# A message-passing kernel on Trainium2: the first node phase moved into the last 93 tiles of the first edge pass

## The chip, the cores and the metric

The kernel runs on one core of one Trainium2 chip (trn2). The metric is the device time of one execution in microseconds (us), less being better. The engines are TensorE (PE, its weight loads PEld), VectorE (DVE), ScalarE (ACT), GpSimd (POOL) and SyncE (SP). SP, ACT and POOL also issue DMAs.

## The reference, cut to what matters

The graph has 12,500 nodes with 64 features and 212,500 edges sorted by destination, each node having at least one edge (its self-loop). Four graph layers follow one another; only the first and the seam to the second matter here:

```python
h = maximum(layernorm(x), 0)
# layer 0
msg = h[src] + (edge_attr_64 @ We_w + We_b)
agg = segment_sum(msg, dst)
u   = (1 + eps) * h + agg
x   = x + relu(u @ W1 + b1) @ W2 + b2
# between the layers
h = maximum(layernorm(x), 0)
# layer 1 reads, per edge, h[src] @ Wa and h[dst] @ Wb
```

## The kernel before, in words

**Node data.** The 12,500 nodes are 98 chunks of 128; seven chunks make a *turn*, so there are 14 turns (`NLOOP`), each with 896 columns (`NC`) of the feature-major tile `agg` and 448 columns (`NF`) of the node-major tiles `x_nm` and `h_nm`.

**The first pass (PL0).** Edges are taken in tiles of 128: 1661 real tiles and 3 of padding, 104 iterations (`NIT`) of 16 (`U`). For each tile GpSimd issues an indirect DMA (`pool_gathers`, L307) that gathers 128 rows of `table[0]` by the index tile `idxw`, which SP fills each half iteration (L314). DVE makes a 0/1 matrix `S` that tells which of 128 consecutive nodes an edge belongs to (`dve_s`, L350). PE multiplies the edge attributes and then the gathered rows by `S` into a PSUM slot, two products that become four matmul instructions because the data is f32 (L1396, a helper line of all matmuls). DVE adds the slot to a 128-column window of `agg` (`dve_add`, L359). Every eight tiles PE also computes the edge terms of layer 1 (16 instructions, 17 rows of input), ACT copies them out of PSUM (`store_terms`, L820) and SP stores them (`terms_out`, L573). SP loads the attributes (`attributes_in`, L566 and L568). Engines meet in a barrier at the end.

**The first node phase (`loop_b`).** After that barrier PE forms a combined weight `wz`, and each turn then goes through these steps, skewed over four turns by `skewed`: PE `Z` (wz times 896 columns of agg, bank 2), ACT `zT` (ReLU), POOL sets agg's columns to zero (L735) and adds b2 to x (L736), PE `O` (seven products with W2, bank 4), DVE adds it to x (L1200), DVE and ACT form the layer norm (sum, centred, squared on ACT, sumsq, var, std on ACT, rstd, normed: L1035 to L1050), POOL interleaves the chunks into two halves (L742, L743), PE `HT` (transposes in pairs, L1453 and L1454), ACT `hT`, PE `TAB` (seven products with the two weights of layer 1), ACT `tab`, and SP stores two tables of the turn (L610 and L611) and waits for them to land. ACT's steps all have line L794. A `Stage` counts the steps of an engine in one semaphore. A barrier ends the phase.

**The second pass (PL1)** gathers from the table that the phase stored, so that none of its gathers may start before the last store has landed.

**Why the order matters.** Destinations are sorted, but a tile's window start is known only at run time. `tiles_before(k)` gives the tile count after which turn k's nodes are surely complete, whatever the graph. For turn 0 it is 1570 of 1661, and it rises by seven a turn. Later layers already interleave a node phase with the end of a pass: `late_slots` runs, for each slot k, the tiles up to `slot_at(k)` and then `body(k)`, in the program order of each engine. In these *late slots* the gathers go by `late_gathers` (L292), the sums lie in banks 6 and 7 in groups of four (`late_slot`), and DVE adds a group only once all four tiles are summed (`late_adds`, L1166).

```python
def tiles_before(k, ahead=0):
    return min(-(-(NC * (k + 1) + E - N) // P) - ahead, -(-E // P) - ahead)
```

## Time and profile before

| | us |
|---|---|
| median of the runs (12951.9 to 12969.99) | 12952.0 |
| the profiled execution's own time | 12948.92 |
| its span | 12947.1 |
| first pass, first to last gather | 82.7 to 2182.8 |
| first node phase with both barriers, to the first gather of PL1 | 2187.9 to 2340.8 |

| engine | busy in the span |
|---|---|
| PE | 8703.5 us (67%) |
| DVE | 6471.9 us (50%) |
| ACT | 1249.7 us (10%) |
| POOL | 9481.5 us (73%) |

A gather is busy for 0.94 us and is followed by 0.30 us of issue, so POOL at 76% is POOL without a pause. The granted PE clock is given as a share of full speed: 0.50 is the lower of its two levels (1.2 GHz) and 1.00 the upper (2.4 GHz); a value between is a mixture over time.

### The profile page before, as it was taken

The numbers are of one execution on the slowest core, as the hardware profiler recorded it, in microseconds if no ns is written. First come the engines' busy times: TensorE is split into PE (matmuls) and PEld (weight loads), VectorE is DVE, ScalarE is ACT, GpSimd is POOL, SyncE is SP. The second block draws the span as 40 slices with busy tenths as digits, with TensorE's granted clock in tenths as the row PEclk, the third lists the DMA queues.
The fourth block names the chain that finished last, engine by engine and source line by source line (L and its number), as shares of the span: only waits on it lengthen the run. The fifth ranks groups of instructions, "written<-read, shape, count | busy, mean of one in ns | idle before, by whom it ended". The sixth has DMA issues, their size and how long they took to land. (4 is left out here: it accounts for less than half of the span.)

```text
span 12947.1 us, 264726 instructions
## 1 busy us (share of the span) xinstructions
PE 8703.5 (67%) x35955; PEld 5867.0 (45%) x35955; DVE 6471.9 (50%) x21931; ACT 1249.7 (10%) x2364; POOL 9481.5 (73%) x10009
## 2 busy tenths in 40 slices
PE   6888888777777777777775555556666666555555
PEld 5666666555555545455552222225444444222222
DVE  4444443555555666666664444445444445444444
ACT  1000001333333310000010000001000001000000
POOL 5777776677777667777766777776777776777777
PEclk6555555555555555555555555556555556555555
DMA  4333332444444311111111111112222221111111
GB/s 101 85 86 86 86 86 70 96 105 104 105 105 105 74 37 40 39 40 40 40 34 29 29 29 29 29 29 61 56 56 56 56 56 53 29 29 29 29 29 37
DMA packets 946658, 749.95 MB, mean 58 GB/s; under 512 B 646152, under 2 KB 661354, under 8 KB 945243
## 3 DMA queue, kind: packets, MB, share of 16 engines
q0 software_dynamic: 314592, 375.63, 12.8%
q1 hardware_dynamic: 612176, 361.38, 10.3%
q14 instruction: 1129, 9.25, 0.2%
q10 hardware_dynamic: 18732, 3.22, 0.1%
q8 instruction: 29, 0.48, 0.0%
HBM read 649.93 MB, written 84.39 MB: 57 GB/s over the span
## 5 line engine op out<-in xcount | busy, mean ns | idle before, releaser
L1396 PE MATMUL PS<-arena 128*64 128x128 f32 (+2 forms) x23278 | 6058.0, 431 | 3735.7 <-DVE agg L359 1757.3
L1396 PEld LDWEIGHTS PS<-arena 128*64 128x64 f32 (+2 forms) x23278 | 3641.4, 223 | 5926.4 <-issue 2871.7
L307 POOL DMA_INDIRECT arena<-table,idxw x4992 | 4741.2, 950 | 1631.8 <-issue 1428.6
L276 POOL DMA_INDIRECT arena<-table,idxw x4608 | 4347.7, 944 | 1472.1 <-issue 1324.8
L359 DVE TENSOR_TENSOR agg<-PS,agg 64x128 f32 (+2 forms) x9600 | 2738.3, 285 | 4786.3 <-PE PS L1396 4351.5
L350 DVE TENSOR_SCALAR arena<-PS,rel 128x128 f32<-128x128 f32 x7976 | 2593.0, 338 | 10.0 <-issue 9.4
L1396 PE MATMUL PS<-W,arena 17*128 17x64 f32 (+4 forms) x4308 | 888.3, 405 | 29.3 <-DMA arena<-ef_in 13.4
L1396 PEld LDWEIGHTS PS<-W,arena 17*128 17x128 f32 (+3 forms) x4308 | 841.5, 310 | 124.8 <-issue 115.5
L1312 DVE TENSOR_TENSOR_SCAN arena<-arena,PS 64x512 f32<-64x512 bf16 x416 | 529.0, 1272 | 583.5 <-PE PS L1577 580.0
L1396 PE MATMUL PS<-big 128*128 128x64 f32 x3328 | 768.1, 412 | 14.0 <-DMA big<-dst_term 11.3
L1396 PEld LDWEIGHTS PS<-big 128*128 128x128 f32 x3328 | 740.7, 327 | 63.3 <-issue 54.6
L1577 PE MATMUL PS<-W,arena 128*64 128x128 f32 x1664 | 516.0, 411 | 260.9 <-DMA arena<-table,idxw 257.7
L1577 PEld LDWEIGHTS PS<-W,arena 128*64 128x64 f32 x1664 | 201.9, 146 | 588.4 <-issue 574.0
L1241 DVE TENSOR_TENSOR arena<-arena 128x256 f32<-128x256 f32 x416 | 181.6, 437 | 514.9 <-DMA arena<-table,idxw 490.1
L794 ACT ACTIVATE h_nm<-h_nm 128x896 f32<-128x896 f32 x28 | 26.4, 943 | 3876.4 <-DVE h_nm L1354 3869.7
L350 DVE TENSOR_SCALAR arena<-W,rel_end 128x128 f32<-128x128 f32 x1672 | 365.1, 297 | 0.2 <-DVE arena L1301 0.2
L926 ACT ACTIVATE arena<-PS 128x256 f32<-128x256 f32 x416 | 159.3, 383 | 1942.4 <-PE PS L1584 1942.4
L820 ACT ACTIVATE arena<-PS 128x512 f32<-128x512 f32 x208 | 124.2, 597 | 1979.7 <-PE PS L1396 1979.7
L871 ACT ACTIVATE arena<-arena 128x256 f32<-128x256 f32 x416 | 173.3, 417 | 1389.5 <-DVE arena L1241 1389.5
L862 ACT ACTIVATE big<-big,W 128x512 f32<-128x512 bf16 x416 | 293.5, 705 | 7.0 <-DMA big<-relative 6.9
L1584 PE MATMUL PS<-W,arena 64*128 64x64 f32 x1664 | 280.6, 321 | 1.9
L292 POOL DMA_INDIRECT arena<-table,src_idx x231 | 228.5, 989 | 70.4 <-issue 66.7
(125 smaller groups left out, 2332.4 us busy)
## 6 DMA issues: line engine op xcount, KB each, us to landing
arena<-table,idxw POOLq DMA_INDIRECT x9600
arena<-table SPq DMA_DIRECT2D x6144, 0.2 KB
arena<-table ACTq DMA_DIRECT2D x6144, 0.2 KB
arena<-ea_in SPq DMA_DIRECT2D x208, 256.0 KB, 3.1
edge_term<-arena SPq DMA_DIRECT2D x208, 256.0 KB
big<-relative SPq DMA_DIRECT2D x208, 256.0 KB
big<-dst_term SPq DMA_DIRECT2D x1664, 32.0 KB
arena<-edge_term SPq DMA_DIRECT2D x208, 256.0 KB
```

What stands on the lines that cost most here:

```text
L276: pool.indirect_dma_start(out=ps.msg[:, j, :], out_offset=None, in_=table[ps.k], in_offset=bass.IndirectOffsetOnAxis(ap=idxw[:, j:j + 1], ...
L292: pool.indirect_dma_start(out=ps.msg[:, t % U, :], out_offset=None, in_=table[ps.k], in_offset=bass.IndirectOffsetOnAxis(ap=src_idx[:, ps. ...
L307: pool.indirect_dma_start(out=ps.msg[:, j, :], out_offset=None, in_=table[ps.k], in_offset=bass.IndirectOffsetOnAxis(ap=idxw[:, j:j + 1], ...
L350: dve.tensor_scalar(out=S[:, j % U, :], in0=numbers, scalar1=column[:, bass.ds(i * U + ps.first + j, 1)], scalar2=None, op0=ALU.is_equal). ...
L359: dve.tensor_tensor(out=win, in0=acc_slot(j, ps.rows), in1=win, op=ALU.add).then_inc(ps.added, 1)
L862: act.activation(gap, rel_all[:, g // 2, g % 2 * 4 * P:(g % 2 + 1) * 4 * P], ACT.Square, bias=neg_col).then_inc(spread, 1)
L871: act.activation(msg1[:, 4 * g:4 * g + 4, 0:D], pre[:, g % 2, :].rearrange("p (t f) -> p t f", t=4), ACT.Relu).then_inc(relued, 1)
L1241: dve.tensor_tensor(pre[:, g % 2, :], pre[:, g % 2, :], msg_f[:, 4 * g * D:4 * (g + 1) * D], ALU.add).then_inc(PL1.used, 1)
L1312: dve.tensor_tensor_scan(out=run[:, g % 2, :], data0=mask[:, g // 2, (g % 2) * 4 * P:(g % 2 + 1) * 4 * P], data1=bank(g % 2, 4 * P, rows=D ...
L1396: return pe.matmul(out_, lhsT, rhs, start=start, stop=stop)
L1577: pe.transpose(bank(g % 2, P, j % 4 * P, D), PL2.msg[:, j, :], w("ident")).then_inc(PL2.used, 1)
L1584: last = pe.transpose(bank(4 + g % 2, D, j * D), run[:, g % 2, j * P:(j + 1) * P], w("ident")[0:D, 0:D])
```

## The change

The first pass keeps its loop for 98 iterations (`LATE0` = 1568 tiles). The last 93 tiles run as late slots with the node phase's steps between them. Slot k of 14 holds four or eight tiles (the last five), and four more slots hold steps alone. In a slot PE does, after the tiles, O of turn k-1, Z of k, TAB of k-4, HT of k-3. The work on GpSimd goes: ACT zeroes agg, DVE adds b2 to all of x in one instruction of 6272 columns ahead of the slots, and the halves are interleaved by the order of the products (`half_next`). The norm of a turn lies in two DVE slots. ACT copies the tables in two pieces into one of two buffers and issues both stores from its own queue; GpSimd waits for the stores and not for the barrier. All edge terms of the late tiles go through bank 5 instead of banks 4 and 5 in turn. `wz` is formed before the pass.

```diff
+TILES = -(-E // P)
+LATE0 = tiles_before(0) // U * U
...
+def slot_at(k, end):
+    if end == TILES:
+        return min(TILES, -(-tiles_before(k) // 4) * 4)
...
 # SP
-            with sp.Fori(1, NIT) as i:
+            with sp.Fori(1, LATE0 // U) as i:
...
+            for i in range(LATE0 // U, NIT):
+                if i == LATE0 // U + 1:
+                    sp.wait_ge(PL0.summed, LATE0 + U)
+                    first_idx(PL1)
+                attributes_in(i, 0)
+                terms_out(i - 1, 1)
+                attributes_in(i, 1)
+                terms_out(i, 0)
             terms_out(NIT - 1, 1)
             barrier(sp, "sp")
-            first_idx(PL1)
-            with sp.Fori(0, NLOOP) as i:
-                BT.after(sp, i, "act.tab")
-                sp.dma_start(table_nm[1][:, nf(i)], tb2_f[:, 0:NF]).then_inc(s_tab[BT], 16)
-                sp.dma_start(dst_rows[:, bass.ds(i * C7, C7), :], n3(tb2_f[:, NF:2 * NF])).then_inc(s_tab[BT], 16)
-                sp.wait_ge(s_tab[BT], i * 32 + 32)
-                sp.sem_inc(BT.sem["sp"], 1)
-            barrier(sp, "sp")
 # POOL
-            pool_gathers(pool, PL0, PL0.used, 1)
-            barrier(pool, "pool")
+            pool_gathers(pool, PL0, PL0.used, 1, LATE0 // U)
+            late_gathers(pool, PL0, PL0.used, LATE0, NT)
+            arrive(pool, "pool")
+            all_stored(pool, BT)
-            skewed(pool, "pool", (B0, B1, BY, BT), loop_b)
             pool_gathers(pool, PL1, PL1.used, 4)
 # ACT
+            def late_terms(frm, to):
+                for n in range(-(-frm // HALF), -(-to // HALF)):
+                    store_terms(n, n % 2, 5)
+            def slot_b(k):
+                if (n := turn_of(k, 2)) is not None:
+                    BY.after(act, n, "dve.centred")
+                    copy(BV, n, "squared", b_sq_f, b_xc_f, func=ACT.Square)
+                if (n := turn_of(k, 0)) is not None:
+                    if n:
+                        B1.after(act, n - 1, "pe.O")
+                    copy(B0, n, "zT", b_zT, bank(2, NC), "pe.Z", func=ACT.Relu, bias=w("b1"))
+                if (n := turn_of(k, 2)) is not None:
+                    copy(BV, n, "std", stat[:, 3], stat[:, 2], "dve.var", func=ACT.Sqrt)
+                if (n := turn_of(k, 4)) is not None:
+                    if n > 1:
+                        act.wait_ge(late_stored[BT][n % 2], 32 * (n // 2))
+                    tab = b_tab[n % 2]
...
+                    copy(BT, n, "tab_even", by_chunk[:, 0::2], bank(0, NA).rearrange("p (c h f) -> p c h f", h=2, f=D),
+                         "pe.TAB")
+                    copy(BT, n, "tab", by_chunk[:, 1::2], bank(1, NB).rearrange("p (c h f) -> p c h f", h=2, f=D))
+                    BT.after(act, n, "act.tab")
+                    act.dma_start(table_nm[1][:, n * NF:(n + 1) * NF], tab[:, 0:NF]).then_inc(late_stored[BT][n % 2], 16)
+                    act.dma_start(dst_rows[:, n * C7:(n + 1) * C7, :], n3(tab[:, NF:2 * NF])
+                                  ).then_inc(late_stored[BT][n % 2], 16)
+                if (n := turn_of(k, 3)) is not None:
+                    split_copy(BT, n, "hT", b_hT, 4, "pe.HT", "pe.TAB<")
+                if (n := turn_of(k, 0)) is not None:
+                    copy(B0, n, "zero", agg[:, n * NC:(n + 1) * NC], w("zero").to_broadcast([P, NC]), "pe.Z")
+            late_slots(PL0, "act", (B0, BV, BT), act, slot_b, late_terms, 4)
+            all_stored(act, BT)
 # DVE
+            setup(dve.tensor_tensor(all_x, all_x, w("b2").rearrange("p (c f) -> p c f", c=1).to_broadcast([P, CHUNKS, D]),
+                                    ALU.add))
...
+            def slot_b(k):
+                rstd = stat[:, 1]
+                if (n := turn_of(k, 2)) is not None:
+                    BV.after(dve, n, "act.squared")
+                    chain(BV, n, "sumsq", dve.reduce_sum(stat[:, 1], b_sq, AX.X))
+                    chain(BV, n, "var", dve.tensor_scalar(stat[:, 2], stat[:, 1], 1.0 / D, LN_EPS, ALU.mult, ALU.add))
+                if (n := turn_of(k, 1)) is not None:
+                    xn = x_nm[:, nf(n)]
+                    B1.after(dve, n, "pe.O")
+                    chain(B1, n, "x", dve.tensor_tensor(xn, bank(4, NF), xn, ALU.add))
+                    chain(BY, n, "sum", dve.reduce_sum(stat[:, 0], n3(xn), AX.X))
+                if (n := turn_of(k, 2)) is not None:
+                    BV.after(dve, n, "act.std")
+                    chain(BV, n, "rstd", dve.reciprocal(rstd, stat[:, 3]))
+                    chain(BV, n, "normed", dve.scalar_tensor_tensor(
+                        out=n3(h_nm[:, nf(n)]), in0=b_xc, scalar=0.0, in1=rstd.to_broadcast([P, C7, D]),
+                        op0=ALU.max, op1=ALU.mult))
+                if (n := turn_of(k, 1)) is not None:
+                    chain(BY, n, "centred", dve.scalar_tensor_tensor(
+                        out=b_xc, in0=stat[:, 0].to_broadcast([P, C7, D]), scalar=-1.0 / D, in1=n3(x_nm[:, nf(n)]),
+                        op0=ALU.mult, op1=ALU.add))
+            late_slots(PL0, "dve", (B1, BY, BV), dve, slot_b, late_adds(PL0), 2)
 # PE
+            def late_tiles0(frm, to):
+                for t in range(frm, to):
+                    if t % HALF == 0:
+                        edge_terms(t // HALF, t // HALF % 2, 5, t // U + 1)
+                    pe.wait_ge(PL0.s_ready, t + 1)
+                    if t % 4 == 0:
+                        pe.wait_ge(PL0.added, t + 4 if t == LATE0 else t)
+                    mm(late_slot(t, P)[D:P], ea[:, t % U, :], S[:, t % U, :])
+                    tile_landed(pe, PL0, t // U, t % U)
+                    mm(late_slot(t, P)[0:D], PL0.msg[:, t % U, :], S[:, t % U, :]).then_inc(PL0.summed, 1)
+            def slot_b(k):
+                if (n := turn_of(k, 1)) is not None:
+                    B0.after(pe, n, "act.zT")
+                    if n > 0:
+                        B1.after(pe, n - 1, "dve.x")
+                    if n > 2:
+                        BT.after(pe, n - 3, "act.hT2")
...
+                    for c in range(C7):
+                        last = mm(bank(4, D, c * D), b_zT[:, chunk(c)], w("w2"))
+                    B1.done(last, "pe", "O")
+                if (n := turn_of(k, 0)) is not None:
+                    pe.wait_ge(PL0.added, tiles_before(n) + 4)
...
+                    for a, b in halves():
+                        last = mm(bank(2, b - a, a), wz[:, :], agg[:, n * NC + a:n * NC + b])
+                    B0.done(last, "pe", "Z")
+                if (n := turn_of(k, 4)) is not None:
+                    BT.after(pe, n, "act.hT2", "act.tab<")
...
+                    for c in next_pairs:
+                        o, at = half_next(c)
+                        last = mm(bank(c % 2, P, at * P), b_hT[o:o + D, chunk(at)], w("wab")[o:o + D])
+                    BT.done(last, "pe", "TAB")
+                if (n := turn_of(k, 3)) is not None:
+                    BV.after(pe, n, "dve.normed")
+                    BT.after(pe, n, "act.hT2<")
+                    if (m := turn_of(k, 1)) is not None:
+                        B1.after(pe, m, "dve.x")
+                    BT.done(pair_transposes(4, h_nm[:, n * NF:(n + 1) * NF]), "pe", "HT")
+            late_slots(PL0, "pe", (B0, B1, BT), pe, slot_b, late_tiles0, 4)
```

## Rows read from the trace of the kernel before

**Rows 1.** Windows: stretch, its us; busy us (count) of PE, PEld, DVE, ACT, POOL; PEclk; DMA share; GB/s
```profile
200.00:2065.00 1865.00, 1593.70 (x8960) 1280.79 (x8960) 779.17 (x2990) 111.61 (x187) 1409.68 (x1495) 0.56 0.31 86
2065.00:2188.00 123.00, 103.32 (x577) 83.25 (x576) 50.32 (x194) 7.16 (x12) 89.19 (x95) 0.54 0.33 81
2190.00:2339.00 149.00, 112.30 (x506) 85.18 (x506) 49.51 (x99) 43.66 (x84) 37.14 (x56) 0.60 0.16 43
10802.00:10918.00 116.00, 85.18 (x627) 78.15 (x626) 73.66 (x187) 43.59 (x55) 73.03 (x73) 0.93 0.22 67
```

**Rows 2.** Timeline (start us, us): last gather of the first pass, first gather of the second
```profile
2181.90 0.95 POOL L307 DMA_INDIRECT arena<-table,idxw  x1 [0.30 <-issue]
...
2340.82 0.99 POOL L307 DMA_INDIRECT arena<-table,idxw  x1 [10.07 <-DVEq L1228]
```

**Rows 3.** Timeline, PE in two turns of the node phase: Z, HT, Z, then O and TAB
```profile
2300.01 3.19 PE L1396 MATMUL PS<-agg,wz 128*128 x4
...
2309.06 0.87 PE L1453 MATMUL PS<-W,arena 128*128 128x128 f32 x3 [2.54 <-POOL arena L743]
...
2309.72 0.42 PE L1454 MATMUL PS<-W,arena 128*64 128x128 f32 x1
...
2309.94 3.19 PE L1396 MATMUL PS<-agg,wz 128*128 x4
...
2312.92 5.09 PE L1396 MATMUL PS<-W,arena 128*128 128x64 f32 x28
```

**Rows 4.** The last turn: x on DVE, the last store, and L611's time to landing
```profile
2323.93 0.62 DVE L1200 TENSOR_TENSOR x_nm<-PS,x_nm 128x448 f32<-128x448 f32 x1
...
2336.50 0.38 SPq L611 DMA_DIRECT2D dst_term<-arena  x1
...
DMA to landing us min/median/max: 2.5/2.5/2.5
```

**Rows 5.** Timeline, first pass: edge terms and tiles on PE, DVE's last matrix before tile 1568
```profile
107.91 0.86 PE L1396 MATMUL PS<-arena 128*64 128x128 f32 x4 [9.54 <-DMA arena<-table,idxw]
...
122.93 3.68 PE L1396 MATMUL PS<-arena 128*64 128x128 f32 x32
...
128.03 1.99 PE L1396 MATMUL PS<-W,arena 17*128 17x64 f32 x16 [1.43 <-DMA arena<-ef_in]
...
2065.05 3.67 PE L1396 MATMUL PS<-W,arena 17*128 17x64 f32 x16
...
2065.46 0.34 DVE L350 TENSOR_SCALAR arena<-PS,rel 128x128 f32<-128x128 f32 x1
```

**Rows 6.** Timeline, PE quicker: Z, O and HT early in the phase, 14 products late
```profile
2196.74 1.77 PE L1396 MATMUL PS<-agg,wz 128*128 128x512 f32 x4 [1.10 <-ACT arena L794]
...
2198.35 1.67 PE L1396 MATMUL PS<-W,arena 128*128 128x64 f32 x14
...
2207.67 0.52 PE L1453 MATMUL PS<-W,arena 128*128 128x128 f32 x3 [3.28 <-POOL arena L743]
...
10859.56 1.80 PE L1396 MATMUL PS<-W,h_nm 128*128 128x128 f32 x14 [1.21 <-DVE big L1367]
```

**Rows 7.** Windows of 10 us where a later layer's late slots have just begun
```profile
8780.00:8790.00 10.00, 9.47 (x41) 8.59 (x42) 4.13 (x10) 0.69 (x1) 7.87 (x8) 0.50 0.12 27
8790.00:8800.00 10.00, 8.55 (x71) 7.73 (x69) 7.53 (x22) 4.49 (x6) 7.56 (x9) 1.00 0.32 110
```

**Rows 8.** DMA issues by line (ns min/median/max): 1664 runs; 896 runs; one row from ACT
```profile
L587 SPq DMA_DIRECT2D relative<-h_nm x1: 13847/13847/13847, 94.2 to 94.2; - x1
...
L611 SPq DMA_DIRECT2D dst_term<-arena x14: 382/382/389, 2217.0 to 2336.5; - x14
...
L248 ACTq DMA_DIRECT2D arena<-table x9216: 213/213/636, 6835.6 to 12813.7; - x197
```

**Rows 9.** Timeline at the pass's start: a long DVE instruction and the gather beside it
```profile
82.22 1.83 DVE L1174 TENSOR_TENSOR h_nm<-big 128x1664 f32<-128x1664 int32 x1
...
82.66 2.35 POOL L307 DMA_INDIRECT arena<-table,idxw  x1 [70.74 <-DMA idxw<-src_idx]
```

More of the change, by code:

```diff
@@ L53, in tiles_before @@
     return min(-(-(NC * (k + 1) + E - N) // P) - ahead, -(-E // P) - ahead)
-def slot_at(k):
+TILES = -(-E // P)
[3 more added lines that the diff above has]
+        return min(TILES, -(-tiles_before(k) // 4) * 4)
     return min(GATHERS, LATE + -(-(k * (GATHERS - LATE)) // (NLOOP - 1) // 4) * 4)
-assert all(slot_at(k) >= tiles_before(k, ROW_TILES) for k in range(NLOOP))
+assert all(slot_at(k, GATHERS) >= tiles_before(k, ROW_TILES) for k in range(NLOOP))
 F32 = mybir.dt.float32
@@ L180, in __init__ @@
                 self.first = ROW_TILES if k > 2 else 0
+                self.late, self.end = (LATE, GATHERS) if k > 2 else (LATE0, TILES)
                 self.summed = sem(f"{name}_summed")
@@ L204, in late_slot, with late_slots @@
             return bank(6 + t // 4 % 2, P, t % 4 * P, rows)
-        def late_slots(who, stages, eng, body, tiles, more):
+        def late_slots(ps, who, stages, eng, body, tiles, more):
             for stage in stages:
                 stage.start(eng, who)
-            at = LATE
+            at = ps.late
             for k in range(NLOOP + more):
                 if k < NLOOP:
-                    tiles(at, slot_at(k))
-                    at = slot_at(k)
+                    tiles(at, slot_at(k, ps.end))
+                    at = slot_at(k, ps.end)
                 body(k)
@@ L499, in gnn @@
         aggc, kept = uT, zT[:, 0:NF]
+        at_b = [U * P * 3 + HALF * P, NC, NF, NF, 4 * P, NC, NC]
+        b_zT, b_xc_f, b_sq_f, b_hT, *b_tab = (big[:, sum(at_b[:k]):sum(at_b[:k + 1])] for k in range(1, len(at_b)))
+        b_xc, b_sq = n3(b_xc_f), n3(b_sq_f)
         z_f, zs_f, zT3, *zr_f = (h_nm[:, k * NC:(k + 1) * NC] for k in range(5))
@@ L524, in gnn @@
         in_pairs = (0, 4, 1, 5, 2, 6, 3)
+        next_pairs = (0, 1, 2, 3, 4, 5, 6)
         def halves():
@@ L1093, in _, with late_adds, tiles @@
             barrier(dve, "dve")
+            def late_adds(ps):
+                def tiles(frm, to):
+                    for t in range(frm, to):
+                        if t == frm or t % U == 0:
+                            n = min(U - t % U, to - t)
+                            b, t0 = dve_bases(slice(ps.first + t, ps.first + t + n)), t
+                        dve.wait_ge(ps.summed, min(t // 4 * 4 + 4, ps.end) + U)
+                        dve.wait_ge(ps.added, t + 4)
+                        win = agg[0:ps.rows, bass.ds(b[t - t0], P)]
+                        dve.tensor_tensor(out=win, in0=late_slot(t, ps.rows), in1=win, op=ALU.add).then_inc(ps.added, 1)
+                        if t + HALF < ps.end:
+                            dve_s(dve, ps, t // U, rel, [t % U + HALF], w("iota"))
+                return tiles
             def sum_pass(ps):
@@ L1098, in sum_pass @@
                 dve_s(dve, ps, 0, rel, range(HALF))
-                with dve.Fori(0, NIT) as i:
+                with dve.Fori(0, ps.late // U) as i:
                     b = dve_bases(bass.ds(i * U, U))
@@ L1154, in row_sums_pass @@
                 row_add(QUADS - 1, 1, LATE)
-            def late_adds(ps):
-                def tiles(frm, to):
-                    for t in range(frm, to):
-                        if t == frm or t % U == 0:
-                            n = min(U - t % U, to - t)
-                            b, t0 = dve_bases(slice(ps.first + t, ps.first + t + n)), t
-                        dve.wait_ge(ps.summed, min(t // 4 * 4 + 4, GATHERS) + U)
-                        dve.wait_ge(ps.added, t + 4)
-                        win = agg[0:ps.rows, bass.ds(b[t - t0], P)]
-                        dve.tensor_tensor(out=win, in0=late_slot(t, ps.rows), in1=win, op=ALU.add).then_inc(ps.added, 1)
-                        if t + HALF < GATHERS:
-                            dve_s(dve, ps, t // U, rel, [t % U + HALF], w("iota"))
-                return tiles
             dve.memset(ef_f[:, :], 1.0).then_inc(s_ones, 1)
@@ L1441, in _ @@
                         mm(acc_slot(j, P)[0:D], PL0.msg[:, j, :], S[:, j, :]).then_inc(PL0.summed, 1)
-            barrier(pe, "pe")
-            mm(bank(7, P), w("wet"), w("w1")).then_inc(s_comb, 1)
-            pe.wait_ge(s_comb, 2)
-            hold(pe)
+            def late_tiles0(frm, to):
+                for t in range(frm, to):
+                    if t % HALF == 0:
[6 more added lines that the diff above has]
+                    mm(late_slot(t, P)[0:D], PL0.msg[:, t % U, :], S[:, t % U, :]).then_inc(PL0.summed, 1)
+                if to == TILES and frm < to:
+                    pe.wait_ge(PL0.summed, TILES + U)
+                    for t in range(TILES, NT):
+                        tile_landed(pe, PL0, t // U, t % U)
+                    pe.sem_inc(PL1.used, 4)
```

159 lines of the change are left out of this document (55 added, 104 removed).

## The prediction

> **What bounds the kernel now.** I read the busy shares first: no engine is full, POOL leads with 73%. So the windows by stage come next. In the first pass POOL issues 1495 gathers in 1865 us, one each 1.25 us, and a gather is followed by nothing but its own issue: the pass goes at the pace of the gathers [rows 1]. PE is busy for 85% of it, but at a granted clock of 0.56, near its lower level (1.2 GHz). In the node phase the picture turns round: POOL has only small work and PE leads with 112 of 149 us, at clock 0.60 [rows 1]. Two starts of Z lie 9.93 us apart, and PE's own work in between is 3.19 + 0.87 + 0.42 + 5.09 = 9.57 us [rows 3], so the phase is PE-bound, 14 turns of about 10 us. The timeline then gives the seam. The last gather of the first pass begins at 2181.9 and the first one of the second at 2340.8 [rows 2]: for 159 us no gather runs, and each microsecond of that gap counts in the end time, since the second pass again goes at POOL's pace. The question is where this first gather of the second pass lands.
>
> **What is moved.** 93 tiles and their 12 groups of edge terms stay, and 14 turns of PE work come between them. Gathers for the 93 tiles need about 120 us from 2063; if they alone set the pace, the phase would shrink to its tail. But PE has to do both jobs, so I cost PE.
>
> At the upper level (2.4 GHz) a tile takes 3.68/8 = 0.46 us and a group of terms 1.99 [rows 5], Z 1.77, O 1.67, TAB 1.80, HT 0.65 (three of four transposes take 0.52) [rows 6]. At the lower level they take 0.86, 3.67 [rows 5], 3.19, 2.1, 3.0 (O and TAB are 5.09 together, split by their moving columns) and 1.29 [rows 3].
>
> **The start.** Terms of tile 1568 begin at 2065.05; DVE is through with its last matrix at 2065.8 [rows 5] and then adds b2 to 6272 columns. The nearest rows are 448 columns in 0.62 [rows 4] and 1664 in 1.83 [rows 9], 1.0 ns a column, so 6.4 us, ending at 2072.3. This stands on the path, since Z of turn 0 wants the sums up to tile 1569 added. The gather of tile 1568 is issued 95 x 1.25 us before the last one, at 2063, so 1570 and 1571 fall inside the b2 instruction. At the start of the pass a gather beside a long two-input DVE instruction lasted 2.35 us instead of 0.94: it ends 0.96 after the DVE instruction does [rows 9]. So I let POOL wait until 2072.3, the gathers of 1570 and 1571 go out by 2074.8, the four tiles are summed at about 2077.5, two adds later Z(0) can start: 2078.4. If gathers aren't held, 2073.7. I take the held value, since the row is the same kind of instruction, and keep both ends.
>
> On this seam the Trainium skill, "SBUF — State Buffer", section "Who interferes with whom", says that a DVE instruction with both inputs in SBUF contends only with GpSimd's reads, and infers that descriptor writing is not held by a tensor_tensor. By it Z(0) starts 4.7 us earlier and the time is 4.7 us less. The row speaks against it.
>
> **PE from Z(0) to the end of slot 13,** upper level: 89 tiles 40.9, 11 groups of terms 21.9, 14 Z 24.8, 13 O 21.7, 10 TAB 18.0, 11 HT 7.2: 134.5 us. Lower level: 76.5 + 40.4 + 44.7 + 27.3 + 30.0 + 14.2 = 233 us. Hand-overs: the turn of before loses 0.4 us in three (9.93 less 9.57); here there are twice as many, 0.8 a turn, 11.2 in all. Bounds are 0 (the waits fall under other work) and 2 us a turn.
>
> Which clock? In the later layers PE is at 9.47 us of 10 at clock 0.50 and in the next 10 us at 1.00 [rows 7], and over a whole stretch of late slots the clock is 0.93 with PE 73% busy [rows 1]. Here PE has more work a turn than there, so it's dense from the start: I take 0.93, that is 14% of the time at the lower level, where work advances at 134.5/233 = 0.58 of the upper pace. (134.5 + 11.2)/(0.86 + 0.14 x 0.58) = 155 us. End of slot 13: 2233.3, 11 us a slot against 8.3 us that the gathers of 6.6 tiles need, so messages are in when PE wants them.
>
> **Do the others keep up?** DVE: 50.3 us for 98 tiles and 49.5 us for 14 turns [rows 1], 3.4 + 3.5 = 6.9 us a slot, under 11. It waits for ACT's std, which stands behind zT and so behind Z, some 2 us, while PE is at TAB and HT: still hidden, and late only if a slot falls under 9 us. ACT: 43.7 us for 14 turns is 3.1 a turn [rows 1], plus zero (about 0.95, as POOL's), terms 0.6 and two issues of at most 0.38 [rows 8]: 5.5 of 11. What queues behind its stores is hT, which O of the next slot but not its tiles wants. SP loses its two stores a turn and keeps loads and terms in the order of before. POOL loses 37.1 us [rows 1], worth nothing by itself beyond the copies in the tail, as PE led there. wz before the pass costs nothing: gathers stand still there until SP's 13.8 us issue is through [rows 8]; without that cover it would be under 1 us.
>
> **The tail.** Z(13) ends TAB + HT = 2.5 us before slot 13 does: 2230.8. O(13) is through 4.3 us later. Before, from x of the last turn to the last landing it took 2336.5 + 2.5 - 2323.9 = 15.1 us [rows 4]. Now POOL's two copies go (about -1.0), rstd and normed of turn 12 come between sum and centred (+0.8), and tab is in two pieces (+0.3): 15.2. Landing at 2250.3, POOL goes on without the barrier: first gather at 2250.6. What the other engines do after their barrier (windows, first matrices) is hidden by the first 16 gathers as before.
>
> **Sum.** 2340.8 - 2250.6 = 90 us less. On the profiled execution's 12948.9 that is 12858.7; the median stands 3 us above it: 12862.
>
> **Rivals.**
> *Quicker still.* No gather held (-4.7), the upper clock all the time (155 to 146, -9), hand-overs hidden (-11): 115 us less, 12837 at the end. For it: the later slots run at 1.00 for 10 us at a time [rows 7]. Against: PE there still shows idle 27%. Chance 0.12.
>
> *A mixed clock or waits in the slots.* Each engine works in its own written order, so one late step holds all after it. With half of the time at the lower level the 155 becomes 185 us (12892); 2 us more a turn of waits adds 17 above the 0.8 taken (12909, and 12920 with the clock at 0.7). For it: clock 0.60 in the node phase [rows 1] although PE led. Chance 0.21.
>
> *The clock stays at 1.2 GHz.* Then 233 + 11 us follow Z(0), itself 3.5 later, and the tail is 2 us longer: first gather at 2343, so 12954, no change; the change would do what it says and yet give nothing, since it moves PE work without removing any. For it: the pass has PE 85% busy at 0.56 [rows 1]. Against: in the pass PE waits for gathers each tile, here it wouldn't. Chance 0.08.
>
> *Slower: ACT's queue is held by its own stores.* L587 with its 1664 runs took 13.85 us to issue [rows 8], and a turn's two stores have 1024 runs. Should a pair cost c us, slots 5 to 13 become 7.5 + c each (TAB, tab, issues, hT, then O and Z, in series), and four more turns in the tail 3.1 + c: first gather at about 2208 + 13c, which passes 2340.8 at c = 10. With c = 13.85 it is 2388: 47 us slower, 12999. Against it: the same 896 runs cost SP 0.38 us each time, and ACT's own issues 0.21 [rows 8]. Chance 0.04.
>
> **The numbers.** Forecast 0.55 (12845 to 12880 as its own spread, by the two starts and hand-overs from 0 to 1.5 us). The range 12837 to 12915 takes in the quick case and nearly all of the mixed one, leaving the two others and a margin out. A measurement of this kernel can tell 0.2%, 26 us, from no change: faster by that is below 12926: 0.55 + 0.12 + 0.21 = 0.88; within it 0.08; slower 0.04.
>
> **What would show it.** In the profile of the changed kernel the first gather of the second pass stands near 2251; PE's clock from 2085 to 2230 is about 0.93 with PE over 85% busy; slots take 11 us on average, Z starts (14 of them) lying about 12.5 us apart after eight tiles and about 8 to 10 after four; one DVE instruction of about 6.4 us at 2066 with a gather of up to 7 us beside it; ACT's issues of the stores below 0.5 us. POOL waits for sums in the slots and isn't the pace. The prediction is wrong if the clock in that stretch is below 0.8, if PE's longest waits there are for DVE or ACT and sum to over 25 us, or if the second pass's gathers pause more in their first 40 us than now, so that the gain at the seam is given back.

## The result and the profile after

The changed kernel takes 12834.8 us (median of 3 runs, 12830.6 to 12835.4) against 12952.0: a ratio of 0.9904, 95% interval 0.9882 to 0.9926. That is 117 us less where 90 were forecast, and 2 us outside the range. The profiled execution took 12830.61 us with a span of 12828.8, 118.3 less than the span of before.

The first two fences are windows and timeline of the changed kernel. The columns of the windows are those of [rows 1]; the first stretch runs from the start of Z of turn 0 to that of turn 13, the second from there to the first gather of the second pass.

```profile
2077.30:2197.58 120.28, 111.69 (x932) 87.51 (x933) 82.89 (x256) 51.48 (x98) 86.67 (x90) 0.94 0.44 112
2197.58:2227.82 30.24, 17.32 (x104) 13.57 (x104) 9.15 (x22) 10.74 (x25) 0.00 (x0) 0.61 0.29 76
```

```profile
2065.43 6.68 DVE L1202 TENSOR_TENSOR x_nm<-x_nm,W 128x6272 f32<-128x6272 f32 x1
2065.47 7.46 POOL L299 DMA_INDIRECT arena<-table,src_idx  x1 [0.30 <-issue]
...
2073.24 0.94 POOL L299 DMA_INDIRECT arena<-table,src_idx  x1 [0.30 <-issue]
...
2077.30 2.08 PE L1422 MATMUL PS<-agg,wz 128*128 128x512 f32 x2 [0.98 <-DVE agg L1119]
...
2190.14 0.95 POOL L299 DMA_INDIRECT arena<-table,src_idx  x1 [0.30 <-issue]
2227.82 0.94 POOL L314 DMA_INDIRECT arena<-table,idxw  x1 [36.73 <-issue]
```

The last two rows answer to [rows 2]. The last gather of the first pass comes 8.2 us later than before, and the first one of the second pass 113.0 us earlier, at 2227.82. The gap without gathers is 37.7 us instead of 158.9. So 113 of the 118 us come at the seam. The other five come in pieces of 3 us and less in the later passes, and such differences also lie between two executions of one kernel.

The third fence is PE's timeline around Z of turn 7. The first line is the end of a group of edge terms, then come four tiles, O, Z, TAB, HT, and the next slot's first four tiles.

```profile
2137.77 1.72 PE L1422 MATMUL PS<-W,arena 17*128 17x64 f32 x14
2139.42 1.09 PE L1422 MATMUL PS<-arena 128*64 128x128 f32 x16
2140.45 1.77 PE L1422 MATMUL PS<-W,big 128*128 128x64 f32 x14
2142.06 1.76 PE L1422 MATMUL PS<-agg,wz 128*128 128x512 f32 x4
2143.75 1.16 PE L1422 MATMUL PS<-W,big 64*128 64x128 f32 x14
2144.84 0.55 PE L1534 MATMUL PS<-W,h_nm 128*128 128x128 f32 x3
2145.22 0.27 PE L1535 MATMUL PS<-W,h_nm 128*64 128x128 f32 x1
2145.42 1.09 PE L1422 MATMUL PS<-arena 128*64 128x128 f32 x16
```

There is no gap: PE goes from one step straight to the next. Sixteen instructions of tiles, that is four tiles, take 1.09 us, and the next step starts 1.03 us after them: 0.26 a tile. TAB takes 1.16.

The fourth fence is one turn in the tail, PE and ACT together.

```profile
2210.80 2.04 PE L1422 MATMUL PS<-W,big 64*128 64x128 f32 x14 [1.77 <-ACT big L792]
...
2212.94 0.98 ACT L792 ACTIVATE big<-PS 128x512 f32<-128x512 f32 x2 [0.65 <-PE PS L1422]
...
2213.95 0.33 ACTq L855 DMA_DIRECT2D table<-big  x1
2214.31 0.46 ACTq L856 DMA_DIRECT2D dst_term<-big  x1
2214.87 0.65 ACT L792 ACTIVATE big<-PS 128x384 f32<-128x384 f32 x2 [0.95 <-ACT big L792]
...
2215.66 2.04 PE L1422 MATMUL PS<-W,big 64*128 64x128 f32 x14 [1.77 <-ACT big L792]
```

Two starts of TAB lie 4.86 us apart. Read along the waits: TAB, two copies of tab on ACT (0.98), two issues on ACT's queue, and only then hT of the next turn (0.65), for which TAB waits. hT's transposes were ready at 2213.9.

### The profile page after: what moved, and what is told of

Same layout as the page of the kernel before. It is cut to its first block and busy times, and to the rows that moved or that the text cites. A ratio compares the mean times of both kernels' runs of the same rounds, so it can differ in the third digit from the quotient of the medians.

```text
span 12828.8 us, 263530 instructions
## 1 busy us (share of the span) xinstructions
PE 8621.4 (67%) x35943; PEld 5806.5 (45%) x35943; DVE 6469.7 (50%) x21918; ACT 1261.5 (10%) x2392; POOL 9452.3 (74%) x9953
## 5 line engine op out<-in xcount | busy, mean ns | idle before, releaser
L314 POOL DMA_INDIRECT arena<-table,idxw x4896 | 4649.4, 950 | 1629.1 <-issue 1436.2
L283 POOL DMA_INDIRECT arena<-table,idxw x4608 | 4347.3, 943 | 1468.0 <-issue 1299.0
L366 DVE TENSOR_TENSOR agg<-PS,agg 64x128 f32 (+2 forms) x9504 | 2710.7, 285 | 4716.5 <-PE PS L1422 4240.4
L357 DVE TENSOR_SCALAR arena<-PS,rel 128x128 f32<-128x128 f32 x7880 | 2558.2, 338 | 10.2 <-issue 9.7
L1422 PE MATMUL PS<-W,arena 17*128 17x64 f32 (+3 forms) x3916 | 812.5, 403 | 28.8 <-DVE wz L1199 12.6
L1422 PEld LDWEIGHTS PS<-W,arena 17*128 17x128 f32 (+2 forms) x3916 | 766.9, 308 | 114.7 <-issue 107.2
L299 POOL DMA_INDIRECT arena<-table,src_idx x327 | 328.9, 1006 | 99.7 <-issue 93.6
```

What stands on the lines that cost most here:

```text
L283: pool.indirect_dma_start(out=ps.msg[:, j, :], out_offset=None, in_=table[ps.k], in_offset=bass.IndirectOffsetOnAxis(ap=idxw[:, j:j + 1], ...
L299: pool.indirect_dma_start(out=ps.msg[:, t % U, :], out_offset=None, in_=table[ps.k], in_offset=bass.IndirectOffsetOnAxis(ap=src_idx[:, ps. ...
L314: pool.indirect_dma_start(out=ps.msg[:, j, :], out_offset=None, in_=table[ps.k], in_offset=bass.IndirectOffsetOnAxis(ap=idxw[:, j:j + 1], ...
L357: dve.tensor_scalar(out=S[:, j % U, :], in0=numbers, scalar1=column[:, bass.ds(i * U + ps.first + j, 1)], scalar2=None, op0=ALU.is_equal). ...
L366: dve.tensor_tensor(out=win, in0=acc_slot(j, ps.rows), in1=win, op=ALU.add).then_inc(ps.added, 1)
L1422: return pe.matmul(out_, lhsT, rhs, start=start, stop=stop)
```

## The experiments

My theory after the result: the slots are set by PE, mostly at the upper clock; PE's products overlap when neighbours use different halves (of the PSUM partitions that they write, or of the rows that they read); the tail is set by ACT's chain with the stores in it. The rivals: the row of tiles was misread for another reason than overlap; DVE or POOL sets the slots; the clock explains all differences. The table gathers what the profile of each kernel shows, in us: from the start of the terms of tile 1568 to Z of turn 0, the 13 slots to Z of turn 13 with their granted clock, the tail to the first gather of the second pass, and the sum. The last column is the time of the profiled execution, whose rest scatters too.

| kernel | to Z(0) | slots | clock | tail | sum | time |
|---|---|---|---|---|---|---|
| changed kernel | 12.4 | 120.3 | 0.94 | 30.2 | 162.9 | 12830.6 |
| the same again (x12) | 12.3 | 127.1 | 0.89 | 30.0 | 169.4 | 12839.2 |
| x1 halves apart | 11.2 | 125.6 | 0.94 | 30.8 | 167.7 | 12834.8 |
| x2 TAB unpaired | 12.3 | 130.4 | 0.85 | 35.3 | 178.0 | 12853.5 |
| x3 b2 from PSUM | 9.0 | 122.3 | 0.90 | 32.9 | 164.3 | 12854.9 |
| x4 stores behind hT | 12.4 | 124.9 | 0.87 | 25.4 | 162.7 | 12833.8 |
| x5 norm in one turn | 11.2 | 143.6 | 0.82 | 32.9 | 187.7 | 12852.2 |
| x6 b2 per turn | 6.5 | 132.0 | 0.85 | 30.6 | 169.1 | 12840.6 |
| x8 zero on GpSimd | 11.3 | 133.6 | 0.90 | 30.8 | 175.8 | 12838.9 |
| x9 stores on SP | 12.2 | 119.8 | 0.92 | 23.0 | 155.0 | 12817.7 |
| x13 the same as x9 | 12.2 | 125.6 | 0.87 | 25.4 | 163.2 | 12824.7 |
| x10 x9 and x3 | 9.0 | 126.4 | 0.86 | 28.0 | 163.4 | 12829.7 |
| x11 x9, b2 before the pass | 6.5 | 127.5 | 0.85 | 28.0 | 162.1 | 12829.6 |

Two rows of one kernel differ by 7 us in the slots (120.3 and 127.1; 119.8 and 125.6), the slower ones at the lower clock. Their sums differ by 6.5 and 8.2 us. Differences of that size say nothing of an edit; durations of single instructions at one level, and waits, do.

**x1: do a tile's two products run side by side?** The edge products of four tiles, which write one half of the slot's partitions, then the message products, which write the other.

```diff
+                        four = range(t, min(t + 4, to))
+                        for u in four:
+                            pe.wait_ge(PL0.s_ready, u + 1)
+                            mm(late_slot(u, P)[D:P], ea[:, u % U, :], S[:, u % U, :])
+                        for u in four:
+                            tile_landed(pe, PL0, u // U, u % U)
+                            mm(late_slot(u, P)[0:D], PL0.msg[:, u % U, :], S[:, u % U, :]).then_inc(PL0.summed, 1)
```

> The late tiles' products in another order: the attribute products of four tiles first (all into PSUM partitions 64 to 127), then the four gathered ones (partitions 0 to 63). The same instructions, the same result. Theory A (the products of a tile that go to the two halves of the array's columns run side by side, which is why four late tiles take 1.09 us): taken apart they take 16 x 0.115 = 1.84 us at the upper clock, so the 89 tiles after Z(0) cost about 0.2 us more each, 18 us in all, and the second pass's first gather comes at 2227.8 + 15 to 18 = 2243 to 2246. Theory B (an instruction costs the same wherever it writes, and the tiles were only mis-read for the clock): no change, 2226 to 2230.

PE's timeline of x1, four tiles at the upper clock (the instructions are those of before, in another order):

```profile
2138.46 1.58 PE L1422 MATMUL PS<-arena 128*64 128x128 f32 x16
```

1.58 us instead of 1.09, so the order is worth 0.12 us a tile, a factor of 1.45. That it isn't 2 has its reason in the single instructions. Two windows of 0.40 us at the upper clock, both within such a group of 16, first of the changed kernel, then of x1:

```profile
2139.60:2140.00 0.40, 0.40 (x10) 0.40 (x10) 0.40 (x2) 0.40 (x1) 0.40 (x1) 1.00 0.64 156
```

```profile
2138.50:2138.90 0.40, 0.40 (x5) 0.40 (x5) 0.40 (x1) 0.40 (x2) 0.40 (x1) 1.00 0.14 26
```

In the changed kernel the trace has the matmul instructions starting in pairs, 0.006 us apart, and one pair every 0.11 us. In x1 they start alone, one every 0.11 us, except from 2138.94 to 2139.33, where the order goes over from one half to the other and instructions of both start side by side. So two halves go on at once and x1 keeps part of the overlap. There the first product of gathered rows starts (2138.95) ahead of attribute products that precede it in the program. The instructions that overlap there belong to different tiles, so it is not the common matrix S of a tile's two products that makes them overlap, and the PSUM bank is the same in both orders.

The 22 groups cost 11 us of PE time by this, PE's busy time in the slots rose by 7.5, and the stretch by 5.4 at the same clock 0.94. The first gather came at 2233.8, between the two theories' numbers. The Trainium skill, "TensorEngine Tiling (Array Packing)", section "Key Properties", says that different tiles of the array can load and multiply in parallel; this trace agrees for plain f32 products whose outputs lie in the two halves of the partitions, with two instructions started every 0.11 us instead of one.

**x2: the same for TAB.** The seven pairs in the order even, then odd, so that neighbours read the same half.

```diff
-        next_pairs = (0, 1, 2, 3, 4, 5, 6)
+        next_pairs = (0, 2, 4, 6, 1, 3, 5)
```

> The seven products of TAB in the order 0, 2, 4, 6, 1, 3, 5, so that neighbours use the same half of the array's rows (64 rows each), not alternate halves. The same result. Theory A (the two row halves run side by side; 14 instructions in 1.16 us): TAB goes to about 1.8 us at the upper clock, 10 TABs in the slots cost 6 us, the four in the tail (lower clock, 2.04 us now, 3.0 then) 4 us: first gather of the second pass 8 to 10 us later, 2236 to 2238. Theory B (no row halves at work, 1.16 us has another cause): within 2 us of 2227.8.

```profile
2147.77 1.72 PE L1422 MATMUL PS<-agg,wz 128*128 128x512 f32 x4
2149.42 1.49 PE L1422 MATMUL PS<-W,big 64*128 64x128 f32 x14
```

Z in the first line shows the upper level, TAB beside it takes 1.49 us instead of 1.16 (in the tail, at the lower level, 2.64 instead of 2.04). Neighbours that read different halves overlap. The price is smaller than I expected because x2's order, too, overlaps where it goes from the even pairs to the odd ones (two start side by side from 2149.97 to 2150.31). A step of a later layer in the changed kernel shows the full price at the lower level (its window has clock 0.50); its 14 instructions all read one half:

```profile
8640.62 3.33 PE L1422 MATMUL PS<-W,agg 64*128 64x128 f32 x14 [1.05 <-DVE arena L1147]
```

That is 3.33 us against TAB's 2.04. The edit also makes neighbours write the same PSUM bank, where they had alternated, so the bank is a rival. In this row the output goes over to another bank after eight instructions, and the next one starts 0.21 us after the last, as those around it do: a change of bank alone gave no overlap. Whether TAB's neighbours would overlap by their row halves alone, in one bank, no run shows.

By these prices 10 slots at 0.33 and 4 turns of the tail at 0.60 are 6 us. The sum is 15 us above the changed kernel's and 9 above its second execution's, more than expected; the excess goes with the clock of 0.85, and that the edit caused that clock isn't shown.

**x3: does the long b2 add hold the gathers?** b2 is first copied to PSUM, so that the add has one input in SBUF only.

```diff
+            setup(dve.tensor_copy(bank(1, D), w("b2")))
+            setup(dve.tensor_tensor(all_x, bank(1, D).rearrange("p (c f) -> p c f", c=1).to_broadcast([P, CHUNKS, D]),
+                                    all_x, ALU.add))
```

> b2 is copied to PSUM first, so the 6272-column add has one input in SBUF and one in PSUM. Theory A (a gather is held as long as DVE uses a second SBUF input): the gather beside it takes 0.94 us instead of 7.46, Z(0) starts 2.5 to 3.5 us earlier (DVE's own 6.7 us stay), the second pass's first gather at 2224 to 2226. Theory B (any long DVE instruction that writes SBUF holds gathers): the gather still takes about 7.5 us and nothing moves (2227 to 2229).

DVE's and GpSimd's timelines of x3:

```profile
2068.04 6.69 DVE L1203 TENSOR_TENSOR x_nm<-PS,x_nm 128x6272 f32<-128x6272 f32 x1
...
2068.16 0.95 POOL L299 DMA_INDIRECT arena<-table,src_idx  x1 [0.30 <-issue]
2069.42 0.94 POOL L299 DMA_INDIRECT arena<-table,src_idx  x1 [0.30 <-issue]
```

The add is as long as before, and the gathers go on beside it at 1.25 us each, where one had lasted 7.46. x10 has the same edit and the same 0.94 us. The other kernels with the add as it was have one gather of 6.3 to 7.5 us, which ends 0.8 us behind the add. In x1, x5 and x8 a gather that began no more than 0.03 us after the add still went through, and the next one was held: this is why their Z(0) comes 1.1 us nearer in the table, without an edit to the start. This settles whether the gather is held: the add with two inputs in SBUF held it, the one with one input there did not. The Trainium skill, "SBUF — State Buffer", section "Who interferes with whom", infers that a tensor_tensor doesn't hold descriptor writing; for the indirect gather as a whole that is no guide, as the measurement shows. Which part of the gather was held, its reading in SBUF or its writing of descriptors, no run separates. Z(0) came 3.4 us nearer to the terms. The slots and tail took 4.8 us more than in the changed kernel's first execution and 1.8 less than in its second, so that the sum can't tell whether the 3.4 us were kept. The whole time was 24 us above the changed kernel's profiled one: 4 stood at the first gather of the second pass and 20 came after it, where nothing is changed; I found no cause for these.

**x4: the stores' issues behind hT.** Only the order of ACT's program changes.

```diff
+                if (n := turn_of(k, 3)) is not None:
+                    split_copy(BT, n, "hT", b_hT, 4, "pe.HT", "pe.TAB<")
                 if (n := turn_of(k, 4)) is not None:
...
-                if (n := turn_of(k, 3)) is not None:
-                    split_copy(BT, n, "hT", b_hT, 4, "pe.HT", "pe.TAB<")
```

> ACT issues a turn's two stores behind hT instead of ahead of it. Theory A (the tail is a chain through ACT's queue: TAB, tab, two issues, hT, TAB; 4.86 us a turn): each of the tail's steps gets 0.9 us shorter, O(13) comes 0.9 earlier, in all 3 to 4.5 us: first gather at 2223 to 2225. Theory B (the tail hangs on the norm of the last turn on DVE): under 1 us, 2227 to 2228.

PE's timeline of x4 in the tail:

```profile
2214.25 2.04 PE L1423 MATMUL PS<-W,big 64*128 64x128 f32 x14 [0.83 <-ACT big L792]
...
2218.17 2.04 PE L1423 MATMUL PS<-W,big 64*128 64x128 f32 x14 [0.83 <-ACT big L792]
```

TAB waits 0.83 us for ACT instead of 1.77 and comes every 3.92 us instead of 4.86; the tail takes 25.4 instead of 30.2 us at nearly the same clock (0.63 and 0.61). ACT's chain, with the stores in it, set the tail. The forecast of the first gather (2223 to 2225) still failed, at 2229.4: the slots took 4.6 us more at a clock of 0.87, and all began 1.7 us later.

**x5: is the norm's spread over two turns worth anything?** "sum" and "centred" move to the turn in which the rest of the norm is done.

```diff
+                    chain(BY, n, "sum", dve.reduce_sum(stat[:, 0], n3(x_nm[:, nf(n)]), AX.X))
+                    chain(BY, n, "centred", dve.scalar_tensor_tensor(
...
-                    chain(BY, n, "sum", dve.reduce_sum(stat[:, 0], n3(xn), AX.X))
-                if (n := turn_of(k, 1)) is not None:
-                    chain(BY, n, "centred", dve.scalar_tensor_tensor(
```

> Undoes one part: sum and centred of a turn stand in the same DVE slot as the rest of its norm, as in the kernel before. The same result. From the start of Z(0) to the first gather of the second pass the changed kernel takes 150.5 us. Theory A (DVE's slot then is a chain through ACT that PE waits for, since HT wants x of the next turn, which stands last): 1.5 to 2.2 us more in each of 12 slots, 168 to 178 us. Theory B (DVE idles anyway, PE sets the slots): within 3 us of 150.5.

PE's waits in the slots, first of x5 (2079 to 2222), then of the changed kernel (2077 to 2198):

```profile
PE PS L1533 <- DVE stat L1222: 12.5, 8, 2.5
```

```profile
PE PS L1422 <- DMA arena<-table,src_idx: 4.3, 4, 1.7
PE PS L1422 <- DVE agg L1119: 2.2, 4, 1.0
PE PS L1422 <- ACT big L792: 2.0, 2, 1.7
PE PS L1534 <- DVE x_nm L1215: 0.5, 1, 0.5
```

HT waits for the norm eight times, 12.5 us in all, and not at all in this way in the changed kernel. The slots take 143.6 us: 16.5 to 23 more than the two executions of the changed kernel. The spread is the part of the change that keeps DVE's chain off PE's path. PE's idle time in the slots rose to 16.8 us from 8.6 and 9.8, since other waits got shorter beside the 12.5; the rest of the excess is PE's busy time, 126.8 us instead of 111.7 and 117.3, and goes with the clock of 0.82.

**x6: b2 added a turn at a time,** 14 short adds in place of the long one.

```diff
+                if (n := turn_of(k, 0)) is not None:
+                    xn = x_nm[:, nf(n)]
+                    setup(dve.tensor_tensor(n3(xn), n3(xn), bcast("b2"), ALU.add))
```

> The 6272-column add of b2 ahead of the slots goes; DVE adds b2 to 448 columns in each slot instead (0.62 us). The same result. Theory A (the long add stands on the path, by itself and by the gather it holds): Z(0) starts 6 to 7 us after tile 1568's terms begin, not 12.4, and nothing is lost later, since DVE has room: first gather of the second pass 4 to 7 us earlier from the terms on (157 us against 162.9). Theory B (the slots are then set by the gathers, which begin no earlier): 2 us or less gained.

Z(0) came 5.9 us nearer, and DVE was busy 90.6 us in the slots instead of 82.9. The stretch took 132.0 us at a clock of 0.85, so that the sum is 6 us worse than one execution of the changed kernel and equal to the other. Neither theory's numbers came out. The start was gained as one of them said. Whether it was lost again in the slots can't be told: PE was busy 121.2 us there instead of 111.7 and 117.3, which goes with the clock, and idle 10.8 instead of 8.6 and 9.8.

**x8: the zeroing of agg back on GpSimd.** `B0` has `pool="zero"` instead of ACT's zero, and GpSimd runs late slots with the gathers in them.

```diff
-        B0 = Stage("b0", pe="Z", act="zT zero", on=dict(pe=AY, act=AX0))
+        B0 = Stage("b0", pe="Z", act="zT", pool="zero", on=dict(pe=AY, act=AX0))
```

> Undoes one part: GpSimd clears a turn's columns of agg again, three slots behind Z, between the gathers; ACT doesn't. The same result. Theory A (the gathers, 8.3 us a slot, stand near PE's 8.8, so 1.2 us more on GpSimd makes it the pace): last gather at 2190 + 14 to 18 us, Z(0) to first gather 150.5 + 6 to 12 us. Theory B (GpSimd runs twelve tiles ahead and hides it): within 2 us of 150.5.

The first window line is the stretch from Z(0) to Z(13) of x8, the second its tail.

```profile
2077.77:2211.38 133.61, 117.36 (x933) 90.53 (x933) 91.13 (x256) 41.05 (x85) 97.58 (x103) 0.90 0.39 101
2211.38:2242.22 30.84, 17.73 (x104) 13.98 (x104) 9.18 (x22) 9.81 (x24) 0.94 (x2) 0.60 0.28 75
```

The slots take 6.5 us more than in x12 at about the same clock, the last gather comes at 2197.46 instead of 2189.5, and DVE's instructions beside GpSimd's copies also got longer (91.1 us instead of 82.9 for the same count). The last gather came earlier than Theory A said (2204 to 2208), and the 164.5 us from Z(0) to the first gather lie above its 162.5. From Z(0) to its last gather GpSimd waits for 1.4 us in x8 and in x12, that is, it works without a pause, and this gather begins 119.7 instead of 113.0 us after Z(0). So GpSimd stands near the pace in the slots. But the edit also slowed DVE: nine of its matrices S took 1.35 us beside a copy of GpSimd's instead of 0.31, and PE waited 7.4 us for DVE's adds instead of 4.8 in x12, and 4.7 us for gathered rows instead of 3.1. Which of the two costs the 6.5 us isn't separated.

**x9: the stores from SP's queue,** where before had them; the loads stay in their order.

```diff
+            def tables_out(group):
+                for n in range(NLOOP):
+                    if group == (-(-slot_at(n + 4, TILES) // HALF) - 1 if n + 4 < NLOOP else NT // HALF - 1):
+                        BT.after(sp, n, "act.tab")
...
-                    act.dma_start(table_nm[1][:, n * NF:(n + 1) * NF], tab[:, 0:NF]).then_inc(late_stored[BT][n % 2], 16)
```

> Undoes one part: the stores of both tables are issued from SP's queue again, each behind the terms of its slot. The same result. Theory A (SP has room, and ACT's two issues and the wait ahead of them stand in the tail's chain): as with the stores behind hT, 3.5 to 5 us less in the tail, Z(0) to first gather 145 to 147 us. Theory B (SP waits for TAB at the slot's end and so issues the loads of attributes late, PE waits for them): 1 to 3 us more a slot, 160 us and over.

Its profiled execution took 12817.7 us, the least of those in the table, and Z(0) to the first gather 142.8 us, less than Theory A's 145. Its tail took 23.0 us:

```profile
2199.74:2222.73 22.99, 12.45 (x104) 9.52 (x104) 9.16 (x22) 10.25 (x25) 0.00 (x0) 0.81 0.38 100
```

The clock is 0.81 there instead of 0.61, so the run left open how much of the 7.2 us belongs to the edit. x13 is the same kernel, executed four times:

> The changed kernel with its 28 table stores issued from SP's queue and nothing else altered, the same kernel as x9, now timed in five rounds. Theory A (the stores' issues in ScalarE's chain cost the tail 5 to 7 us, whatever the clock does): the median is 5 to 12 us below that of the changed kernel measured before (12834.8 and 12839.2), so 12825 to 12832, and in its profile the last turn's Z to the first gather of the second pass takes 23 to 28 us instead of 30. Theory B (x9's 12817.7 was the clock's luck and ScalarE's issues hide elsewhere): the median is 12833 to 12841 and the tail takes 30 us again.

```profile
2204.40:2229.80 25.40, 16.44 (x104) 12.74 (x104) 9.16 (x22) 10.61 (x25) 0.00 (x0) 0.63 0.34 91
```

At a clock of 0.63 the tail is 25.4 us, exactly that of x4: 4.8 us for the issues in ACT's chain, and 2.4 more in x9 for the clock. The tails that ran lower agree: 28.0 us at 0.56 with SP's stores (x10, x11) and 32.9 at 0.55 with ACT's (x3, x5). The median is 12826.7 us (12817.4 to 12834.3, 4 runs), ratio 0.9911 [0.9894, 0.9927].

**x10 to x12: two combinations and the changed kernel, timed side by side.** x10 is x9 with x3's edit. x11 is x9 with the b2 add, from PSUM, ahead of the whole first pass:

```diff
-            sum_pass(PL0)
...
+            setup(dve.tensor_copy(bank(1, D), w("b2")))
+            setup(dve.tensor_tensor(all_x, bank(1, D).rearrange("p (c f) -> p c f", c=1).to_broadcast([P, CHUNKS, D]),
+                                    all_x, ALU.add))
+            sum_pass(PL0)
```

> The stores on SP's queue and b2 read from PSUM together. Theory A (both costs stand one behind the other on the path): 8 us from the stores and 3 from the start, terms of tile 1568 to first gather 150 to 154 us against 162.9, 8 to 12 us faster than the changed kernel. Theory B (an earlier start is given back in the slots through waits for messages or a lower clock, as when b2 was added per turn): no better than with the stores alone, 154 to 157 us.

> The stores on SP's queue, and the whole add of b2 before the first pass, where GpSimd stands still for 18 us anyway until SP has issued the next indices. Theory A (hidden there, and gone from the seam): terms to Z(0) 6.5 us against 12.4, terms to first gather 147 to 151, 11 to 16 us faster than the changed kernel. Theory B (given back in the slots): 154 to 157 us. If the add isn't hidden at the start, the first pass ends up to 6.7 us later.

> The changed kernel once more, as the measure for the two beside it. Z(0) to the first gather of the second pass 150.5 us, give or take 4 by the clock's course; the time within 0.15% of 12834.8 (the passes themselves differ by up to 8 us between executions).

| kernel | median us (runs) | ratio to before |
|---|---|---|
| changed kernel again | 12839.2 (12835.0 to 12843.0, 5) | 0.9916 [0.9902, 0.9929] |
| x10 | 12827.9 (12825.8 to 12837.1, 4) | 0.9909 [0.9894, 0.9924] |
| x11 | 12830.2 (12823.6 to 12831.1, 4) | 0.9908 [0.9893, 0.9923] |

x12 itself missed one of its numbers: 157.1 us from Z(0) to the first gather where 150.5, give or take 4, was expected. In x11 the add costs the seam nothing and Z(0) comes 6 us nearer. Its slots take 127.5 us at clock 0.85, as long as x12's, and its sum is 7.3 us less; but x13, with the later start and a higher clock (0.87 in the slots, 0.63 in the tail where x11 has 0.56), is only 1.1 us above it. So it isn't settled whether the earlier start reaches the first gather. The windows of x12 and x11 from Z(0) to Z(13), in this order:

```profile
2076.45:2203.59 127.14, 117.34 (x932) 90.12 (x933) 83.31 (x257) 51.50 (x98) 86.64 (x90) 0.89 0.41 106
```

```profile
2071.03:2198.56 127.53, 121.17 (x933) 95.10 (x933) 83.27 (x257) 50.96 (x98) 86.05 (x90) 0.85 0.39 105
```

x10's sum of 163.4 us and x11's of 162.1 are above what either theory expected of them (at most 157); their slots ran at 0.86 and 0.85, their tails at 0.56. The three timed kernels with SP's stores (x10, x11, x13) lie 9 to 12.5 us below x12 in the median, but the intervals of their ratios overlap with its own, and the kernel before was itself 4 us faster beside x13 (12942.7) than beside the others (12947.1). That stores on SP give 5 us in the tail is shown by x4, x9 and x13; that they beat the changed kernel in the whole time is likely and not settled, and which of x9, x10 and x11 is best isn't either.

## Why the prediction was right in direction and off in size

- **The seam sets the gain: right.** Of 118 us, 113 lie between the last gather of one pass and the first of the next, and the second pass gave none of it back.
- **The start: right.** The b2 add lasted 6.68 us (6.4 forecast), the gather beside it ended 0.82 us after it (0.96), and Z(0) began at 2077.3 (2078.4). x3 shows that the held gather is 3.4 us of this, and x11 that the add itself is 2.5 more.
- **PE from Z(0) to the end of slot 13: the step that failed.** Forecast 154.9 us, measured 123.7 (2077.30 to 2201.02). The term that was mis-sized is the tile, "3.68/8 = 0.46 us" at the upper level from [rows 5]. The window of before around that row shows the lower level, and the window at the terms' row beside it the upper:

```profile
122.90:126.60 3.70, 3.70 (x33) 3.28 (x32) 2.83 (x12) 0.60 (x1) 0.71 (x1) 0.50 0.31 90
128.00:130.00 2.00, 1.97 (x18) 1.91 (x18) 0.00 (x0) 0.00 (x0) 1.39 (x3) 1.00 0.10 24
```

So 0.46 is the price at 1.2 GHz for tiles in a row, and the 0.86 that I took for the lower level is one tile alone, with its run-out and without a neighbour to overlap. At the upper level a tile takes 0.26: 89 × 0.20 = 18 us too much. The reason for the low price is the overlap of a tile's two products, which x1 shows at the upper level. The second term is TAB. I split the 5.09 us of [rows 3] between O and TAB by moving columns and took 1.80 at the upper level from a row of 128 rows [rows 6]. TAB has 64 rows and takes 1.16; ten of them, 6 us too much. Before's tail had the row that would have said so, at the lower level, without O beside it:

```profile
2327.37 2.04 PE L1396 MATMUL PS<-W,arena 64*128 64x128 f32 x14 [0.83 <-ACT arena L794]
```

From start to start at the upper level the steps take 0.26 (tile), 1.92 (terms), 1.70 (Z), 1.61 (O), 1.09 (TAB) and 0.59 (HT), so PE's sum is about 106 us instead of 134.5; 18 remain for clock and hand-overs, where I had 20. The rival that stays at 1.2 GHz had the same two errors: 89 × 0.40 for tiles and 10 × 0.96 for TAB make it 45 us too dear, so its "no change" didn't follow either.
- **The clock: right where it mattered.** 0.94 from Z(0) to Z(13) (0.93 forecast) with PE busy 111.7 of 120.3 us, 93%. The second execution had 0.89, 7 us more. That PE would stay at the lower level, as in most of the pass, fell.
- **Do the others keep up: half right.** DVE and ACT do, thanks to the norm's spread (x5). "POOL waits for sums in the slots and isn't the pace" was wrong: with a slot at 8.8 us (123.7/14) instead of 11 it waits 1.8 us in all, and PE waited 4.3 us for gathered rows instead. x8, with more work on GpSimd, points the same way.
- **The tail: under-priced by 9.5 us.** From the end of slot 13 to the first gather I had 17.3 us, measured 26.8. 3.3 are in O(13), which waited 2.34 us for hT on ACT; I had written that hT, not the issues, is wanted, without carrying it into the slot where no tiles stand before O. Then x of the last turn to the first gather took 21.7 us (2206.09 to 2227.82) instead of 15.5 (15.2 to the landing and 0.3 to the gather): the taken row [rows 4] was of a turn with SP's stores, where TAB doesn't wait for ACT's issues, and 4.86 us a turn is what the chain with them takes; x4, with the stores out of the way, has 3.92. This is the mechanism of the rival "ACT's queue is held by its own stores", at 0.33 + 0.46 us a pair instead of the 13.85 it feared.
- **The sum.** 31 us too much in the slots, 9.5 too little in the tail, 1 in the start: 23 us at the first gather (2250.6 against 2227.8), and some 4 us from elsewhere.

## What to carry to other kernels

Before a duration enters a sum as the price at one clock level, read the granted clock of the window around that very row, and take the row of the same shape, order and neighbours; a lone instruction and one in a row of its kind are two prices. When an engine's steps are moved into slots beside other work, its own program order matters most where the other work ends: put what the next engine waits for ahead of stores and copies. A gain at the start of a stretch has to be read at its end, and against more than one execution of the kernel that it is compared with: here two executions differ by 6.5 us at the first gather, so that the earlier starts of 3 to 6 us in x3, x6 and x11 can be neither seen nor denied there.

## What was not expected of the hardware

- Plain f32 products whose outputs fall alternately into the two halves of the partitions overlap: four tiles in 1.09 us, 1.58 in x1's order, which still overlaps once. Products of 64 rows that alternate between row halves: 14 instructions in 1.16 us and 1.49 (x2), 2.04 and 2.64 at the lower level, and 3.33 there when all read one half.
- A DVE add with two SBUF inputs held an indirect gather for all of its 6.68 us, and with one input in PSUM not at all (x3, x10).
- The same kernel's granted clock over the same work was 0.94 in one execution and 0.89 in another, 0.92 and 0.87 for x9 and x13, with 6 to 7 us between them. What sets its course is open.
- A store's issue on ACT's queue took 0.33 us for the table and 0.46 for the term. What made it dear was not its length but that hT stood behind it: 4.86 us a turn instead of 3.92 (x4).
